# Level-0 cross attention: two elementwise operations of a tile go from VectorE to POOL

## The chip, the cores and the metric
One core of a Trainium2 chip runs the whole program in one launch. The metric is the device time of one execution in microseconds (us), median of the runs. In profiles, PE is TensorE (matmuls; PEld its weight loads), DVE is VectorE, ACT is ScalarE, POOL is GpSimd, SP issues the DMAs. L600 is line 600 of the kernel before.

## The reference
Two layers of cross attention, attention and a feed-forward part on x of 128 x 32 rows of 128 values (float32). Only the first step is touched:

```python
x = x + L0_xattn(ctx_1024, ctx_1024, layernorm(x), mask, W_out, b_out)

q = query.reshape(N, Lq, 16, 8); k = key.reshape(N, Lk, 16, 8); v = values.reshape(N, Lk, 16, 8)
energy = einsum('nqhd,nkhd->nhqk', q, k)            # Lq = 32, Lk = 257
energy = where(mask == 0, -1e+20, energy)
attn = softmax(energy / sqrt(8), axis=3)
out = einsum('nhqk,nkhd->nqhd', attn, v).reshape(N, Lq, 128)
return out @ W_out.T + b_out
```

## The kernel before
The stage works through 32 tiles (NT) of 4 batches each (TB), 128 rows of x a tile. Each engine has its own program of steps, and semaphores tie them together. In step i the work of several tiles is interleaved by hand: the scores of tile i, the softmax and attention of tile i-1, the output of tile i-2, and what tile i+1 will need. DVE, ACT and POOL run four steps in one pass of a hardware loop (`steps`), PE's program is written out in full.

A tile goes this way. PE transposes its context (`context`, L646, in two halves or duos) into the bank pA, and ACT copies it to `ctxT` (L466). PE makes the scores of a duo in pS (`scores`, L671). DVE adds the mask while it evicts them and takes the maxima (`take_scores`, L542, four instructions a batch; `maxima`, L560 to L562). ACT takes the exponentials (L479, four a batch) with their sums. PE transposes the probabilities through pA and pB (`turn`, L682, L686), ACT copies pA (L488) and DVE copies pB (L569), and PE multiplies them with the context (`attend`, L698, into pO). The last key, number 257, is not in these matmuls: its part is added at the end.

The output of a tile is finished two steps later. DVE makes `share` (L577 to L579: one over the sum, and the weight of the last key). POOL spreads it to `spreader` (L443, two instructions of 128x512), PE makes 128x256 of it in pX (`spread_out`, L710), and ACT copies that to `apart` (L494). POOL multiplies its second half with the last key's context: `left_p` (L420). DVE picks each head's rows out of pO (`pick`, L585), and `fold` adds up the picked parts to `raw` (L591). Then `scaled = raw * apart` (L596) and `attnT = scaled + left_p` (L600) follow, both 128x128. PE multiplies `attnT` with the output weights (`project`, L719), and DVE adds the result to x (`add`, L605).

The order of each engine's program in a step matters. POOL: `spreaders(i-2)`, `queries(i+1)`, `left_part(i-2)`, `mask(i+1)` (L436, the mask to float, 128x1028). DVE: `add(i-3)`, `take_left`, scores of batch 0, copy 0, `pick(i-2)`, scores of batch 1, maxima 0, copy 1, scores of batch 2, copy 2, `fold(i-2)`, scores of batch 3, maxima 1, copy 3, `shares(i-1)`. PE ends its step with `left_scores(i+1)` and `project(i-2)`, and begins the next with the first half of `context`, then `scores` of the first duo. ACT begins its step with the copy of that context and goes on with the exponentials of batches 2 and 3 of the tile before.

Both bank pairs that are used here are single: the transposes of context and probabilities share pA, and a new duo of scores waits until DVE has evicted the one before (`banks_free`).

```python
pe.wait_ge(out_ready, n + 1)          # project
need(pe, apart_ready, n + 1)
need(pe, added, n)
nc.tensor.matmul(pX_out, lhsT=attnT[:, s, :], rhs=woutT[:, :], start=True, stop=True).then_inc(projected, 1)
```

Of the kernel before, what the change touches and what calls it, by code (L numbers as in the profile page):

```python
# [10 lines left out]
ALU = mybir.AluOpType  # L11
# [32 lines left out]
def need(eng, sem, value):  # L44

    if not isinstance(value, int) or value > 0:
        eng.wait_ge(sem, value)
# [61 lines left out]
def bcast(ap, axis, n):  # L109

    ap = ap.unsqueeze(axis)
    shape = list(ap.shape)
    shape[axis] = n
    return ap.broadcast_to(shape)
# [181 lines left out]
def l0_cross_attention(nc, env, name):  # L296
# [7 lines left out]
    i = env.i  # L304
    ctx_in, mask_in = i["ctx_1024"], i["mask_Bx1xSxS2_ik1"]
    with ExitStack() as own:
# [29 lines left out]
        apart = sb("a_apart", [P, 2, 2, P])  # L336
        left_p = sb("a_left_p", [P, 2, P])
        probT = sb("a_probT", [P, 2, KC, G * P])
        picked = sb("a_picked", [P, TB, HL, S])
        raw = sb("a_raw", [P, P])  # L340
        scaled = sb("a_scaled", [P, P])
        attnT = sb("a_attnT", [P, 2, P])
# [10 lines left out]
        def prefetch(sp):  # L353
# [3 lines left out]
            for j in range(QUAD):  # L357
# [20 lines left out]
        attended, pick_ready, raw_ready, scaled_ready = sem("a_attended"), sem("a_pick_ready"), sem("a_raw_ready"), sem("a_scaled_ready")  # L378
        share_ready, spreader_ready, spread, apart_ready, leftp_ready = (sem("a_share_ready"), sem("a_spreader_ready"), sem("a_spread"),
                                                                         sem("a_apart_ready"), sem("a_leftp_ready"))  # L380
        out_ready, projected, added = sem("a_out_ready"), sem("a_projected"), sem("a_added")
# [4 lines left out]
        @block.sync  # L386
        def _(sp):
            load_early(sp, env)
            with sp.Fori(1, NQ) as k:
                for j in range(QUAD):  # L390
                    sp.wait_ge(maskf_ready, QUAD * (k - 1) + j + 1)
                    load_mask(sp, QUAD * k + j, j)
                    sp.wait_ge(attended, TB * (QUAD * (k - 1) + j + 1))
                    load_ctx(sp, QUAD * k + j, j)

        def is_tile(n):
            return not isinstance(n, int) or 0 <= n < NT
# [4 lines left out]
        def steps(eng, step, first, last):  # L402

            for i in range(first, QUAD):
                step(i, i % QUAD, i // QUAD)
            with eng.Fori(1, NQ - 1) as k:
                for j in range(QUAD):
                    step(QUAD * k + j, j, k)
            for i in range(NT - QUAD, last + 1):
                step(i, i % QUAD, i // QUAD)  # L410

        @block.gpsimd
        def _(pool):
            env.semaphores.clear_used(pool)

            def left_part(n, s):
                if is_tile(n):
                    pool.wait_ge(apart_ready, n + 1)
                    need(pool, out_ready, n - 1)
                    nc.gpsimd.tensor_tensor(left_p[:, s, :].rearrange("e (b q) -> e b q", b=TB), apart[:, s, 1, :].rearrange("e (b q) -> e b q", b=TB),  # L420
                                            bcast(left_t[:, bass.ds(n * TB, TB)], 2, S), ALU.mult).then_inc(leftp_ready, 1)

            def queries(n, s):
                if is_tile(n):
                    need(pool, scored, DUOS * (n - 1))
                    need(pool, left_scored, n - 1)
                    qt = env.xlnT[:, bass.ds(n * P, P)].rearrange("e (b q) -> e b q", b=TB)
                    nc.gpsimd.tensor_tensor(q_heads[:, s, :, :, :], bcast(qt, 2, HL), bcast(bcast(hlmask[:, :], 1, TB), 3, S), ALU.mult)
                    nc.gpsimd.tensor_copy(left_s[:, s, :, :], left_g[:, bass.ds(n * TB, TB), :]).then_inc(q_ready, 1)

            def mask(n, s, o, k):
                if is_tile(n):
                    pool.wait_ge(mask_here[o], 16 * HL * (k + 1))
                    need(pool, top_ready, DUOS * (n - 1))
                    pool.sem_inc(waited_p, 1)
                    nc.gpsimd.tensor_scalar(mask_f[:, s, :, :], mask_i[:, o, :, :], 0.0, MASKED, ALU.is_equal, ALU.mult).then_inc(maskf_ready, 1)  # L436

            def spreaders(n, s):
                if is_tile(n):
                    pool.wait_ge(share_ready, n + 1)  # L440
                    need(pool, spread, n)
                    for w in range(2):
                        last = nc.gpsimd.tensor_tensor(spreader[:, w, :, :], bcast(share[:, s, w, :], 2, S), bcast(qmask[:, :], 1, BG), ALU.mult)  # L443
                    last.then_inc(spreader_ready, 1)

            def step(i, j, k):
                s, o = j % 2, (j + 1) % 2
                spreaders(i - 2, s)
                queries(i + 1, o)
                left_part(i - 2, s)  # L450
                mask(i + 1, o, (j + 1) % QUAD, k + (j + 1) // QUAD)

            pool.wait_ge(masks_ready, 1)
            pool.wait_ge(leftg_ready, 2)
            steps(pool, step, -1, NT + 1)

        @block.scalar
# [56 lines left out]
        def _(dve):  # L514
# [72 lines left out]
            def fold(n, s):  # L587
                if is_tile(n):
                    dve.wait_ge(pick_ready, n + 1)
                    need(dve, scaled_ready, n)  # L590
                    nc.vector.tensor_reduce(raw[:, :].rearrange("e (b q) -> e b q", b=TB),  # L591
                                            picked[:, :, :, :].rearrange("e b l q -> e b q l"), X, ALU.add).then_inc(raw_ready, 1)
                    dve.wait_ge(apart_ready, n + 1)
                    dve.wait_ge(raw_ready, n + 1)
                    need(dve, out_ready, n)
                    nc.vector.tensor_tensor(scaled[:, :], raw[:, :], apart[:, s, 0, :], ALU.mult).then_inc(scaled_ready, 1)  # L596
                    dve.wait_ge(leftp_ready, n + 1)
                    dve.wait_ge(scaled_ready, n + 1)
                    need(dve, projected, n - 1)
                    nc.vector.tensor_tensor(attnT[:, s, :], scaled[:, :], left_p[:, s, :], ALU.add).then_inc(out_ready, 1)  # L600

            def add(n):
                if is_tile(n):
# [6 lines left out]
            def step(i, j, k):  # L610
                s, o = j % 2, (j + 1) % 2
                add(i - 3)
                take_left(i, s)
                take_scores(i, s, 0, 0)
                copy_turned(i - 1, 0)
                pick(i - 2)
                take_scores(i, s, 0, 1)
                maxima(i, s, 0)
                copy_turned(i - 1, 1)
                take_scores(i, s, 1, 0)  # L620
                copy_turned(i - 1, 2)
                fold(i - 2, s)
                take_scores(i, s, 1, 1)
                maxima(i, s, 1)
                copy_turned(i - 1, 3)
                shares(i - 1, o)
# [2451 lines left out]
```

## Time and profile before

| | |
|---|---|
| median of 3 runs | 1844.62 us (1844.26 to 1848.11) |
| profiled execution, its own time | 1845.79 us |
| span of its instructions | 1843.9 us |
| mean granted clock of PE | 0.879 of full speed |
| busy: PE, DVE, ACT, POOL | 1407.4, 1234.5, 985.4, 608.1 us |

The time of an execution holds the span and what lies around it, here 1.9 us. The busy times are sums over all stages, and the stage of this change fills the span up to some 499 us. The shares of the whole span therefore say little about it, and it has to be read in stretches of its own.

### The profile page before, as it was taken

The numbers are of one execution on the slowest core, as the hardware profiler recorded it, in microseconds if no ns is written. First come the engines' busy times: TensorE is split into PE (matmuls) and PEld (weight loads), VectorE is DVE, ScalarE is ACT, GpSimd is POOL, SyncE is SP. The second block draws the span as 40 slices with busy tenths as digits, with TensorE's granted clock in tenths as the row PEclk, the third lists the DMA queues.
The fourth block names the chain that finished last, engine by engine and source line by source line (L and its number), as shares of the span: only waits on it lengthen the run. The fifth ranks groups of instructions, "written<-read, shape, count | busy, mean of one in ns | idle before, by whom it ended". The sixth has DMA issues, their size and how long they took to land. (4 is left out here: it accounts for less than half of the span.)

```text
span 1843.9 us, 57497 instructions
## 1 busy us (share of the span) xinstructions
PE 1407.4 (76%) x21290; PEld 1069.0 (58%) x21290; DVE 1234.5 (67%) x3816; ACT 985.4 (53%) x2563; POOL 608.1 (33%) x622
## 2 busy tenths in 40 slices
PE   3888898888778727888638999689988953098990
PEld 2666666666565614444416996456657841098980
DVE  5798898989749784576643554646667887166662
ACT  3888888888547316565312552268556742055550
POOL 2455455455112003333114004212106610660606
PEclk7999999999769858899769999789999976599995
DMA  6133233222000400000091111236100003132313
GB/s 160 49 81 85 71 73 92 71 71 60 11 12 2 172 1 1 2 1 1 18 244 42 48 47 44 82 118 184 46 5 2 0 1 96 51 99 58 100 57 91
DMA packets 129312, 112.95 MB, mean 61 GB/s; under 512 B 17832, under 2 KB 118000, under 8 KB 129008
## 3 DMA queue, kind: packets, MB, share of 16 engines
q1 hardware_dynamic: 122992, 97.85, 19.5%
q0 software_dynamic: 6144, 12.60, 2.3%
q8 instruction: 130, 2.13, 0.5%
q14 instruction: 46, 0.38, 0.1%
HBM read 84.17 MB, written 26.25 MB: 60 GB/s over the span
## 5 line engine op out<-in xcount | busy, mean ns | idle before, releaser
L479 ACT ACTIVATE a_prob<-a_prob,a_bias 128x256 f32<-128x256 f32 x512 | 253.1, 498 | 14.4 <-DVE a_score_l L562 14.2
L542 DVE CUSTOM_DVE_ANT_0 a_prob<-a_pS,a_mask_f 128x256 f32<-128x256 f32 x512 | 186.2, 420 | 31.0 <-PE a_pS L671 21.2
L443 POOL TENSOR_TENSOR a_spreader<-a_share,a_qmask 128x512 f32<-128x512 f32 x64 | 65.8, 1048 | 195.7 <-DVE a_share L579 195.7
L436 POOL TENSOR_SCALAR a_mask_f<-a_mask_i 128x1028 f32<-128x1028 int32 x32 | 118.9, 3715 | 5.1 <-issue 2.5
L671 PE MATMUL a_pS<-a_ctxT,a_q_heads 32*32 32x256 f32 x4096 | 99.4, 396 | 24.6 <-DVE a_top L542 12.5
L2118 POOL DMA_INDIRECT f_rows<-f_slots_out,f_slot x64 | 62.8, 980 | 123.7 <-issue 71.4
L682 PE MATMUL a_pA<-ident,a_prob 128*128 128x128 f32 x512 | 95.7, 309 | 7.7 <-ACT a_probT L488 4.8
L682 PEld LDWEIGHTS a_pA<-ident,a_prob 128*128 128x128 f32 x512 | 71.5, 208 | 49.0 <-issue 46.7
L479 ACT ACTIVATION_READ_ACCUMULATOR a_prob<-a_prob,a_bias 128x1 f32 x512 | 97.4, 190 | 0.0
L569 DVE COPY a_probT<-a_pB 128x512 f32<-128x512 f32 x128 | 88.1, 688 | 4.8 <-PE a_pB L686 4.6
L1994 ACT ACTIVATE f_own_gate<-f_gate 128x352 f32 x80 | 39.5, 496 | 91.3 <-PEq L1721 70.4
L686 PE MATMUL a_pB<-ident,a_prob 128*128 128x128 f32 x512 | 84.7, 288 | 2.3 <-DVE a_probT L569 1.6
L698 PE MATMUL a_pO<-a_probT,a_ctx_n 128*32 128x128 f32 x2048 | 84.0, 281 | 0.7 <-issue 0.4
L671 PEld LDWEIGHTS a_pS<-a_ctxT,a_q_heads 32*32 32x32 f32 x4096 | 54.0, 104 | 50.6 <-issue 38.0
L2109 POOL DMA_INDIRECT f_slots_in<-f_rows,f_slot x64 | 63.8, 997 | 52.4 <-DVE f_rows L2289 28.2
L466 ACT ACTIVATE a_ctxT<-a_pA 128x512 f32<-128x512 f32 x64 | 43.1, 674 | 70.1 <-PE a_pA L646 70.1
L488 ACT ACTIVATE a_probT<-a_pA 128x512 f32<-128x512 f32 x128 | 74.4, 581 | 7.3 <-PE a_pA L682 7.0
L2118 POOL DMA_INDIRECT e_y<-e_slots_out,e_slot x32 | 31.5, 983 | 136.3 <-SPq L2151 126.9
L686 PEld LDWEIGHTS a_pB<-ident,a_prob 128*128 128x128 f32 x512 | 73.3, 209 | 3.3 <-DVE a_probT L569 2.2
L2071 PE MATMUL f_pX<-ident,f_rows 128*128 128x128 f32 x80 | 22.7, 283 | 66.9 <-DMA f_rows<-f_slots_in 66.0
L2079 PE MATMUL f_pG<-f_xT,f_own_gate 128*128 128x128 f32 (+1 forms) x480 | 68.9, 281 | 0.0
L2768 POOL TENSOR_TENSOR d_qx<-d_pairsq,d_jmask 128x512 f32<-128x512 f32 x32 | 33.3, 1039 | 107.0 <-DVE d_pairsv L2840 74.7
(526 smaller groups left out, 4101.5 us busy)
## 6 DMA issues: line engine op xcount, KB each, us to landing
a_mask_i<-in_mask_Bx1xSxS_ik SPq DMA_DIRECT2D x128, 128.5 KB, 4.3
a_ctx_n<-in_ctx SPq DMA_DIRECT2D x32, 512.0 KB, 4.4
c_ctx_n<-in_ctx SPq DMA_DIRECT2D x16, 512.0 KB, 4.0
xln<-in_ctx SPq DMA_DIRECT2D x16, 512.0 KB, 3.9
f_slots_in<-zero SPq DMA_DIRECT2D x20, 256.0 KB, 3.2
f_rows<-f_slots_in SPq DMA_DIRECT2D x80, 64.0 KB, 1.8
f_slots_out<-f_res SPq DMA_DIRECT2D x80, 64.0 KB, 1.6
e_slots_in<-zero SPq DMA_DIRECT2D x10, 256.0 KB, 3.2
```

The source lines that it names most:

```text
L436: nc.gpsimd.tensor_scalar(mask_f[:, s, :, :], mask_i[:, o, :, :], 0.0, MASKED, ALU.is_equal, ALU.mult).then_inc(maskf_ready, 1)
L443: last = nc.gpsimd.tensor_tensor(spreader[:, w, :, :], bcast(share[:, s, w, :], 2, S), bcast(qmask[:, :], 1, BG), ALU.mult)
L479: last = nc.scalar.activation(prob[:, s, b, g, :], prob[:, s, b, g, :], ACT.Exp, bias=bias[:, s, m:m + 1], scale=SCALE, accum_out=total[:, ...
L488: nc.scalar.activation(probT[:, b % 2, 0, :], pA[:, :], ACT.Copy).then_inc(probTa_ready, 1)
L542: last = nc.vector.tensor_tensor_reduce(prob[:, s, b, g, :], pS[:, g, e, :], mask_f[:, s, b, 0:KC * P], 1.0, LOWEST, ALU.add, ALU.max, top ...
L569: nc.vector.tensor_copy(probT[:, b % 2, 1, :], pB[:, :]).then_inc(probTb_ready, 1)
L671: last = nc.tensor.matmul(pS[h * S:(h + 1) * S, g, e, :], lhsT=q_heads[r, s, 2 * d + e, h, :], rhs=ctxT[r, s, 2 * d + e, :], start=True, s ...
L682: last = nc.tensor.transpose(pA[:, g * P:(g + 1) * P], prob[:, s, b, g, 0:LEFT:KC], env.ident[:, :])
L686: last = nc.tensor.transpose(pB[:, g * P:(g + 1) * P], prob[:, s, b, g, 1:LEFT:KC], env.ident[:, :])
L698: last = nc.tensor.matmul(pO[g * S:(g + 1) * S, b, :], lhsT=ctx_n[:, j, b, c, g * S:(g + 1) * S], rhs=probT[:, b % 2, c, g * P:(g + 1) * P ...
L2079: last = nc.tensor.matmul(chunks(bank, s)[0:m, c, :], lhsT=w[:, s, at:at + m], rhs=xT[:, s, :], start=True, stop=True)
L2118: pool.indirect_dma_start(y[:, at, k, :], None, r.slots_out[q][:, :], bass.IndirectOffsetOnAxis(r.slot[:, q, k, t:t + 1], 0)).then_inc(fet ...
```

## The change
`scaled` and `attnT` are issued on POOL in a new function `combine`, the last one in POOL's step, and leave `fold` on DVE. Their operands, shapes, values and order are the same. The wait of `scaled` for the `attnT` before it falls away, since both are now in order on POOL behind waits. `fold` keeps its wait that the `scaled` of the tile before has been taken.

```diff
+            def combine(n, s):
+                if is_tile(n):
+                    pool.wait_ge(apart_ready, n + 1)
+                    pool.wait_ge(raw_ready, n + 1)
+                    nc.gpsimd.tensor_tensor(scaled[:, :], raw[:, :], apart[:, s, 0, :], ALU.mult).then_inc(scaled_ready, 1)
+                    pool.wait_ge(leftp_ready, n + 1)
+                    pool.wait_ge(scaled_ready, n + 1)
+                    need(pool, projected, n - 1)
+                    nc.gpsimd.tensor_tensor(attnT[:, s, :], scaled[:, :], left_p[:, s, :], ALU.add).then_inc(out_ready, 1)
+
             def step(i, j, k):
                 s, o = j % 2, (j + 1) % 2
                 spreaders(i - 2, s)
                 queries(i + 1, o)
                 left_part(i - 2, s)
                 mask(i + 1, o, (j + 1) % QUAD, k + (j + 1) // QUAD)
+                combine(i - 2, s)
...
                     nc.vector.tensor_reduce(raw[:, :].rearrange("e (b q) -> e b q", b=TB),
                                             picked[:, :, :, :].rearrange("e b l q -> e b q l"), X, ALU.add).then_inc(raw_ready, 1)
-                    dve.wait_ge(apart_ready, n + 1)
-                    dve.wait_ge(raw_ready, n + 1)
-                    need(dve, out_ready, n)
-                    nc.vector.tensor_tensor(scaled[:, :], raw[:, :], apart[:, s, 0, :], ALU.mult).then_inc(scaled_ready, 1)
-                    dve.wait_ge(leftp_ready, n + 1)
-                    dve.wait_ge(scaled_ready, n + 1)
-                    need(dve, projected, n - 1)
-                    nc.vector.tensor_tensor(attnT[:, s, :], scaled[:, :], left_p[:, s, :], ALU.add).then_inc(out_ready, 1)
```

## Rows read from the trace of the kernel before

**Rows 1.** Busy time by stretch, 100.0 to 443.9 us.
```profile
core 0: us, PE busy (x) PEld busy (x) DVE busy (x) ACT busy (x) POOL busy (x), PEclk, DMA share, GB/s
...
100.00:443.90 343.90, 306.93 (x6955) 229.34 (x6956) 311.32 (x1287) 287.00 (x989) 178.54 (x148) 1.00 0.31 76
```

**Rows 2.** Timeline of POOL: start, length, operation, idle before and its releaser.
```profile
119.89 2.06 POOL L443 TENSOR_TENSOR a_spreader<-a_share,a_qmask 128x512 f32<-128x512 f32 x2 [5.74 <-DVE a_share L579]
...
123.72 0.40 POOL L420 TENSOR_TENSOR a_left_p<-a_apart,a_left_t 128x128 f32<-128x128 f32 x1 [0.64 <-ACT a_apart L494]
124.20 3.71 POOL L436 TENSOR_SCALAR a_mask_f<-a_mask_i 128x1028 f32<-128x1028 int32 x1
...
147.44 2.06 POOL L443 TENSOR_TENSOR a_spreader<-a_share,a_qmask 128x512 f32<-128x512 f32 x2 [5.81 <-DVE a_share L579]
161.85 2.06 POOL L443 TENSOR_TENSOR a_spreader<-a_share,a_qmask 128x512 f32<-128x512 f32 x2 [6.29 <-DVE a_share L579]
...
454.32 2.06 POOL L443 TENSOR_TENSOR a_spreader<-a_share,a_qmask 128x512 f32<-128x512 f32 x2 [5.77 <-DVE a_share L579]
```

**Rows 3.** Waits, 100 to 450 us: waiter, releaser, sum, times, longest.
```profile
ACT a_ctxT L466 <- PE a_pA L646: 49.5, 50, 1.6
...
DVE a_prob L542 <- PE a_pS L671: 11.8, 24, 1.0
```

**Rows 4.** Timeline of DVE, the end of one step.
```profile
128.57 1.06 DVE L591 TENSOR_REDUCE a_raw<-a_picked 128x128 f32<-128x512 f32 x1
...
130.10 0.29 DVE L600 TENSOR_TENSOR a_attnT<-a_scaled,a_left_p 128x128 f32<-128x128 f32 x1
130.32 0.42 DVE L542 CUSTOM_DVE_ANT_0 a_prob<-a_pS,a_mask_f 128x256 f32<-128x256 f32 x1
...
133.36 0.17 DVE L579 TENSOR_TENSOR a_share<-a_score_l,a_share 128x16 f32<-128x16 f32 x1
```

**Rows 5.** Timeline of PE, the same step.
```profile
122.00 0.65 PE L710 MATMUL a_pX<-a_spreader,a_lhead 128*32 128x128 f32 x16 [0.46 <-POOL a_spreader L443]
...
124.31 0.66 PE L646 MATMUL a_pA<-ident,a_ctx_n 128*128 128x128 f32 x4
...
130.45 0.49 PE L719 MATMUL a_pX<-a_woutT,a_attnT 128*128 128x128 f32 x2
```

**Rows 6.** Timeline of ACT, the same step, and a later `context` of PE.
```profile
118.64 0.51 ACT L479 ACTIVATE a_prob<-a_prob,a_bias 128x256 f32<-128x256 f32 x1 [0.30 <-DVE a_score_l L562]
...
123.43 0.58 ACT L488 ACTIVATE a_probT<-a_pA 128x512 f32<-128x512 f32 x1
...
131.41 0.62 ACT L466 ACTIVATE a_ctxT<-a_pA 128x512 f32<-128x512 f32 x1 [0.83 <-PE a_pA L646]
...
333.79 0.58 ACT L488 ACTIVATE a_probT<-a_pA 128x512 f32<-128x512 f32 x1
...
334.43 0.66 PE L646 MATMUL a_pA<-ident,a_ctx_n 128*128 128x128 f32 x4 [0.36 <-ACT a_probT L488]
```

**Rows 7.** Timeline of DVE and PE, a step after the loop branch.
```profile
147.10 0.17 DVE L579 TENSOR_TENSOR a_share<-a_score_l,a_share 128x16 f32<-128x16 f32 x1
...
153.07 1.48 PE L671 MATMUL a_pS<-a_ctxT,a_q_heads 32*32 32x256 f32 x64 [0.25 <-DVE a_top L542]
...
156.72 1.05 DVE L591 TENSOR_REDUCE a_raw<-a_picked 128x128 f32<-128x512 f32 x1
```

**Rows 8.** POOL's two-input operations: ns least/median/most; two rows of its timeline.
```profile
L420 POOL TENSOR_TENSOR a_left_p<-a_apart,a_left_t x32: 398/399/502, 66.8 to 496.4; 128x128 f32<-128x128 f32 x32
...
L1339 POOL TENSOR_TENSOR b_mix<-b_mix,b_parts x24: 1259/1266/1275, 739.8 to 896.3; 128x512 f32<-128x512 f32 x24
...
704.32 1.47 POOL L1318 TENSOR_TENSOR b_squares<-b_vT 128x512 f32<-128x512 f32 x1
...
893.48 4.08 POOL L1339 TENSOR_TENSOR b_mix<-b_mix,b_parts 128x512 f32<-128x512 f32 x3 [12.26 <-DVE b_parts L1477]
```

**Rows 9.** Timeline of POOL and DVE at the last tile.
```profile
496.43 0.50 POOL L420 TENSOR_TENSOR a_left_p<-a_apart,a_left_t 128x128 f32<-128x128 f32 x1 [1.66 <-ACT a_apart L494]
496.96 0.29 DVE L600 TENSOR_TENSOR a_attnT<-a_scaled,a_left_p 128x128 f32<-128x128 f32 x1 [0.29 <-POOL a_left_p L420]
```

## Prediction
> **What bounds the kernel now.** The change touches only the level-0 cross attention, so I first look at that stage by itself: the busy time of each engine in the stretch from 100.0 to 443.9 us [rows 1]. VectorE (DVE) leads with 311.3 of 343.9 us, TensorE (PE) is close behind with 306.9 (matmul records overlap a little, so it is not quite that full), ScalarE (ACT) has 287.0, POOL has 178.5. The granted clock is 1.00 there, so no term below depends on a clock level. DVE loses work in this change and POOL, with half its time idle, gets it; the question is which loop of waits sets the step.
>
> The start of the spreaders marks each step of POOL [rows 2]. From 119.89 to 454.32 there are 24 periods: 5 of some 14.37 us (147.44 to 161.85 is one; each is the step after DVE's loop branch), one of 14.86, and 18 that average 13.76. These 13.76 us I follow through one step, 119.89 to 133.62.
>
> The table of waits for the stretch says where engines stand idle for one another [rows 3]: ACT waits 49.5 us for the transposes of the context (`context`, L646), the largest wait of a nearly full engine, and DVE 11.8 us for scores. The loop of today is then read off the DVE and PE timelines [rows 4, 5]. The shares of a tile end on DVE at 133.53 (133.36 + 0.17); 0.09 later POOL begins the spreaders, 2.06 us; 0.05 later PE begins `spread_out`. One step earlier the same point is 122.00. From there PE runs without a gap to the second `context`, 124.31, and 5.32 us later `raw` ends on DVE (scores, their eviction, the copy, the fold: 128.57 + 1.06 = 129.63). From `raw` to the end of the shares it is 3.90 us of unbroken DVE work. Sum: 0.09 + 2.06 + 0.05 + 2.31 + 5.32 + 3.90 = 13.73, the whole period. So DVE's `scaled` and `attnT` are on the path that sets the step.
>
> There is a second loop, and it is a little shorter [rows 4 to 6]. `raw` end 129.63, `attnT`, `project` on PE at 130.45 (0.82 after `raw`), the first `context` of the next step behind it, ACT's copy of it at 131.41 (0.96 after `project`), 0.62 long, and then ACT's exponentials. Those run with the copies without a gap from 118.64 to 124.01 (123.43 + 0.58) in the step before: 5.37. The second `context` needs the bank that this last copy frees; where PE did wait for that, it began 0.06 after the copy (333.79 + 0.58 to 334.43). Then 5.32 to `raw` again. Sum without the first term: 0.96 + 0.62 + 5.37 + 0.06 + 5.32 = 12.33; with 0.82 it is 13.15. That is 0.6 below the period, and it shows as slack: at 118.64 the exponentials wait 0.30 for DVE's maxima, although the context copy is done.
>
> **The change, part by part.**
> *Removed from DVE.* `attnT` takes 0.29, `scaled` and the waits lie between it and `raw`, and the next eviction begins at 130.32, which is 0.69 after `raw` [rows 4]. Without the two it can start some 0.07 before the recorded end of the reduction, as that eviction does against `attnT` (130.10 + 0.29 = 130.39). So DVE gets 0.76 us back in each step, between `raw` and the shares, and the first loop falls to 13.73 - 0.76 = 12.97.
>
> *Added to POOL.* Two 128x128 TENSOR_TENSORs, a wait for `raw`, and a wait of POOL for itself between the two. No such pair is in the trace, so call c the time from the end of `raw` to the start of `project` and bound its parts. (1) DVE to POOL: 0.09 as for the spreaders; 0.17 after a loop branch (147.27 to 147.44) [rows 2, 7]. (2) One instruction: `left_p` has the size, 0.399, at most 0.502 [rows 8], but one of its operands is a repeated one; `b_mix`, whose two operands are both full, takes 1.266 for 128x512 where the spreaders take 1.03. Taking the fixed part of POOL from left_p and spreaders ((1.03 - 0.40)/384 a column, 0.19 fixed), a full pair is 0.19 + (1.27 - 0.19)/4 = 0.46. I take 0.45, with 0.40 and 0.50 as bounds. (3) POOL waiting for POOL: three `b_mix` that each wait for the one before last 4.08 together, (4.08 - 3 x 1.266)/2 = 0.14 between them [rows 8]. I take 0.15; the lower end is 0.08, the gap between `left_p` and the mask, which do not wait for each other (123.72 + 0.40 to 124.20) [rows 2], and the upper one 0.17, as in (1). (4) POOL to PE: 0.05 as for `spread_out`. So c = 0.09 + 0.45 + 0.15 + 0.45 + 0.05 = 1.19; bounds 0.09 + 0.40 + 0.08 + 0.40 + 0.05 = 1.02 and 0.17 + 0.50 + 0.17 + 0.50 + 0.06 = 1.40. With it in place of 0.82 the second loop is 12.33 + 1.19 = 13.52 (13.35 to 13.73).
>
> *Queue on POOL.* POOL's order becomes spreaders, queries, left part, mask, combine. The mask ends at 124.20 + 3.71 = 127.91, 1.7 us before `raw`, so it does not hold the combine. Behind the combine are the next spreaders: they become ready 3.90 - 0.76 = 3.14 after `raw`, the combine is over after 1.14. So no wait is handed on there. On PE the waiting `project` has the first `context` and the scores of the next tile behind it, and ACT waits for that context: this is the second loop, already priced. The way from `project` over those scores and PE's own work to `spread_out` leaves out ACT's 5.37 and is the shorter one: PE waits 0.46 for the spreaders there today [rows 5].
>
> *No DMA moves*, and fold's guard on `scaled` is a step old when it is asked, so it costs nothing under the cover of a whole step; were that cover gone, the fold would wait out the part of c that is over, at most 1.4 us a step.
>
> *The step after the loop branch.* DVE's branch sits between shares and the next tile. Shares end 147.27, second scores begin 153.07 (5.80), `raw` ends 157.77 (4.70) [rows 7]. With the 3.90 that is 14.40, today's long period. After the change: 3.14 + 5.80 + 4.70 = 13.64, still over the second loop's 13.52, so these five gain all of 0.73 (14.37 to 13.64).
>
> *The last tile.* Today `scaled` on DVE runs beside `left_p` on POOL, and `attnT` ends at 497.25 [rows 9]. On POOL they stand in a row behind `left_p` (ends 496.93): 496.93 + 0.10 + 0.45 + 0.15 + 0.45 = 498.08, 0.8 later. Some 0.5 come back because the shares of that tile are no longer behind two operations of the tile before. Net a loss of 0.3.
>
> *Sum.* 18 x (13.76 - 13.52) = 4.3; 5 x 0.73 = 3.65; less 0.3: 7.65 us, 0.4%. The first four steps and the odd one of 14.86 I leave as they are. The profiled execution took 1845.8 us (span 1843.9 and 1.9 around it), 1.2 above the median of the runs, so 1838.1 against its own time and 1837 against the median. With c at its bounds: 1.02 gives 18 x 0.41 = 7.4, 3.65, less 0.3 = 10.7 (1834); 1.40 gives 18 x 0.03 = 0.5, 5 x 0.64 = 3.2, less 0.3 = 3.4 (1841).
>
> **The rivals.** The measurement of this kernel can't tell less than 0.2%, 3.7 us, from no change.
>
> *All of DVE's time comes back.* If `project` did not hold ACT, every step would give 0.76: 23 x 0.76 = 17.5 us, 1827. For it: DVE is the fullest engine, and its 0.76 lie on the loop that sets the period. Against: the second loop is only 0.6 shorter today, and the change lengthens it.
>
> *POOL costs twice what DVE costs.* DVE takes 0.29 for each operation; at double, 0.59, c = 0.09 + 0.59 + 0.15 + 0.59 + 0.05 = 1.47. The second loop is then 13.80: 18 x -0.04 = -0.7, 5 x 0.57 = 2.85, less 0.3: 1.85 us gained, 1843, no change that can be told. Against it stands `left_p`, 0.40 beside 0.29, a ratio of 1.4 at this size; for it, the 1.27 of `b_mix` shows that POOL's price depends on the operands. Between c = 1.39 and 1.71 the change ends within 3.7 us on either side. The Trainium skill has this as a rule (GPSIMD Engine Reference, section 4.1, Engine selection): elementwise work with two inputs belongs on VectorE, as GPSIMD is about 2x slower at it. By that rule the time is this rival's; the row on `left_p` does not agree at this size.
>
> *The path through POOL is longer than what DVE gives back (slower).* Place: the two operations run just as DVE begins four evictions. One POOL row of a later stage is much longer than others of its size: 1.47 for 128x512, where the spreaders take 1.03, a factor 1.43 [rows 2, 8]. Were each operation 0.50 x 1.43 = 0.72 and both waits at their upper ends, c = 0.17 + 0.72 + 0.17 + 0.72 + 0.06 = 1.84, the second loop 14.17: 18 x -0.41 = -7.4, 5 x 0.20 = 1.0, less 0.3: 6.7 slower, 1851. It decides from c = 1.71 up. Against it: the 32 `left_p` run beside the same kind of evictions, and their median is 0.399 beside a least of 0.398 [rows 8].
>
> **How the numbers follow.** The forecast (c up to 1.39) 0.58; all of DVE's time 0.05; POOL at double, no change 0.25; slower 0.12. Faster 0.63, same 0.25, slower 0.12. The forecast's own range is 1834 to 1841; to leave out no more than 2 in 10 it has to take in the no-change case, up to 1846; the low end stays at 1834, less half a microsecond for the spread of the runs.
>
> **What would show it.** Right: the two new rows on POOL at 0.40 to 0.50, `project` 1.0 to 1.4 after `raw`, normal periods near 13.5 and the long ones near 13.6; ACT's exponentials no longer wait for DVE's maxima, they follow the context copy at once; DVE idle more, ahead of the second scores. Wrong: periods near 13.0 (the loop through `project` did not bind), or operations on POOL over 0.6 with periods of 13.8 and more; also a mask that is still running when `raw` ends, which would put 3.7 us of POOL into the path.

## The result, and the profile after

| | before | after |
|---|---|---|
| median of 4 runs each, same chip | 1845.17 us (1844.26 to 1848.11) | 1862.58 us (1860.62 to 1864.75) |
| ratio, 95% interval | | 1.0091 [1.0079, 1.0104] |
| span of the profiled execution | 1843.9 us | 1858.7 us |

The change makes the kernel 17 us slower. First the stretch of [rows 1] in the kernel after, with the same columns:

```profile
100.00:443.90 343.90, 297.26 (x6510) 219.43 (x6511) 286.41 (x1155) 268.98 (x930) 189.56 (x186) 0.96 0.30 73
```

DVE did give up work, but PE and ACT did less in the same time too, and the granted clock is no longer 1.00. So something stands still. The periods between the spreaders say where. Before, 24 of them were sorted into 18 normal ones, 5 behind DVE's loop branch and one odd one; the same 24 tiles after, and the periods at either end (31 in all):

| sum of periods, us | before | after | difference |
|---|---|---|---|
| first 4 | 58.1 | 57.4 | -0.7 |
| 18 normal | 247.7 (mean 13.76) | 245.0 (mean 13.61, median 13.56) | -2.7 |
| 5 behind the branch | 71.8 (mean 14.37) | 96.9 (mean 19.39) | +25.1 |
| the odd one | 14.9 | 13.6 | -1.3 |
| last 3 | 38.4 | 34.8 | -3.6 |

Everything became shorter but five steps, and these grew by 5.0 us each. POOL's timeline of the kernel after shows two normal steps with the two new rows and then such a step (145.82 to 165.35); it answers to [rows 2]:

```profile
128.78 0.46 POOL L450 TENSOR_TENSOR a_scaled<-a_raw,a_apart 128x128 f32<-128x128 f32 x1 [1.62 <-DVE a_raw L602]
...
129.37 0.46 POOL L454 TENSOR_TENSOR a_attnT<-a_scaled,a_left_p 128x128 f32<-128x128 f32 x1
131.84 2.06 POOL L443 TENSOR_TENSOR a_spreader<-a_share,a_qmask 128x512 f32<-128x512 f32 x2 [2.00 <-DVE a_share L590]
...
142.69 0.45 POOL L450 TENSOR_TENSOR a_scaled<-a_raw,a_apart 128x128 f32<-128x128 f32 x1 [1.67 <-DVE a_raw L602]
143.28 0.46 POOL L454 TENSOR_TENSOR a_attnT<-a_scaled,a_left_p 128x128 f32<-128x128 f32 x1
145.82 2.06 POOL L443 TENSOR_TENSOR a_spreader<-a_share,a_qmask 128x512 f32<-128x512 f32 x2 [2.09 <-DVE a_share L590]
165.35 2.06 POOL L443 TENSOR_TENSOR a_spreader<-a_share,a_qmask 128x512 f32<-128x512 f32 x2 [2.01 <-DVE a_share L590]
```

DVE's timeline of the same stretch, which answers to [rows 4, 7]. Ahead of line 608 DVE's loop jumps back to its head (`add`, line 608, is the first operation of the next pass):

```profile
141.46 1.08 DVE L602 TENSOR_REDUCE a_raw<-a_picked 128x128 f32<-128x512 f32 x1
...
145.49 0.17 DVE L590 TENSOR_TENSOR a_share<-a_score_l,a_share 128x16 f32<-128x16 f32 x1
150.78 0.29 DVE L608 TENSOR_TENSOR x<-a_pX,x 128x128 f32 x1 [5.12 <-issue]
...
161.08 1.07 DVE L602 TENSOR_REDUCE a_raw<-a_picked 128x128 f32<-128x512 f32 x1
```

Before, the row at the same place was this:

```profile
147.81 0.29 DVE L605 TENSOR_TENSOR x<-a_pX,x 128x128 f32 x1 [0.54 <-issue]
```

The releaser is "issue": DVE waits for no semaphore. The only data `add` needs are those of `project`, and PE's timeline of the kernel after [rows 5, 7] has that done at 144.28, while DVE stands until 150.78. What depends on DVE then waits in its turn:

```profile
143.79 0.49 PE L722 MATMUL a_pX<-a_woutT,a_attnT 128*128 128x128 f32 x2 [0.58 <-POOL a_attnT L454]
...
151.66 1.08 PE L713 MATMUL a_pX<-a_spreader,a_lhead 128*32 128x128 f32 x16 [3.79 <-DVE a_score_l L563]
152.67 1.13 PE L685 MATMUL a_pA<-ident,a_prob 128*128 128x128 f32 x4
...
156.98 1.93 PE L674 MATMUL a_pS<-a_ctxT,a_q_heads 32*32 32x256 f32 x64
```

The table of waits of the kernel after, from 100 to 470 us (waiter, releaser, sum, times, longest), has the five stalls and two of their followers beside the two pairs of [rows 3]:

```profile
ACT a_ctxT L477 <- PE a_pA L649: 61.1, 50, 3.1
...
DVE x L608 <- issue: 26.5, 5, 6.0
DVE a_prob L553 <- PE a_pS L674: 21.9, 41, 2.6
...
PE a_pX L713 <- DVE a_score_l L563: 19.8, 5, 4.7
...
ACT a_apart L505 <- PE a_pX L713: 14.6, 5, 3.7
```

In the kernel before, DVE's wait at this place was 2.4 us in its five times. The 24.1 us more are the 25.1 of the table above but for 1 us. In the page's section on the DMA queues (packets, MB, share) one line has other packets, that of q14, one of two queues that bring instructions (the other, q8, has 130 packets and 2.13 MB in both). Before, and then after:

```profile
q14 instruction: 46, 0.38, 0.1%
```

```profile
q14 instruction: 71, 0.58, 0.1%
```

That is 25 packets more, five for each of five stalls, of 8 KB each (0.20 MB / 25), which is 128 instructions of 64 bytes in the compiled program. They come with the jumps: from 200 to 300 us, with two jumps in each kernel, q14 moves no packet before and 9 after.

### The profile page after: what moved, and what is told of

It reads as the page before. It is cut to its first block and busy times, and to the rows that moved or that the text cites. A ratio compares the mean times of both kernels' runs of the same rounds, so it can differ in the third digit from the quotient of the medians.

```text
span 1858.7 us, 57497 instructions
## 1 busy us (share of the span) xinstructions
PE 1412.8 (76%) x21290; PEld 1071.6 (58%) x21290; DVE 1225.4 (66%) x3752; ACT 984.5 (53%) x2563; POOL 638.2 (34%) x686
## 3 DMA queue, kind: packets, MB, share of 16 engines
q8 instruction: 130, 2.13, 0.5%
```

## The experiments

The theory after this reading, called FETCH: the two operations left the code of the first tiles as well, so 8 instructions fewer stand ahead of DVE's loop (338 in place of 346, counted in the compiled program). The loop moved up across the edge of a block of code, now reaches over one block more, and is fetched anew at every jump. The rivals: POOL's longer program (POOL CODE), and the moved work itself (HANDOVER: attnT or scaled on POOL hold up the branch step). The instruments are waits that are already satisfied: two of them are one instruction in the compiled program and change no data.

**8 instructions put back ahead of DVE's loop.**
```diff
+            for _ in range(16):
+                dve.wait_ge(masks_ready, 1)
             steps(dve, step, 0, NT + 3)
```


> The changed kernel with 8 instructions more on DVE ahead of the stage's first step (16 waits on a semaphore that is already there, two in an instruction), as many as the change took away from that place. Theory FETCH: the 5 to 6 us at DVE's loop branch are instruction fetch; taking 8 instructions out ahead of the loop moved the loop's head back over the edge of a fetch block, so that the loop no longer stays loaded. Then the idle before the first instruction after the branch falls from 5.1 to 6.0 us back to about 0.5, the five long periods from 18.1 to 20.4 us to about 13.6 to 13.9, the others stay at 13.56, and the time is 1837 (1834 to 1841). Theory HANDOVER: DVE waits there for a result that now comes over POOL (the add of a tile, behind project); then the 8 instructions change nothing: 1862, periods as in the changed kernel. Theory POOL CODE: the longer loop on POOL is what is fetched; nothing changes either, 1862.

Measured: 1832.94 us (1831.80 to 1834.71), ratio to before 0.9937 [0.9921, 0.9954]; that is 1 us below the range expected. The five branch steps take 13.50 to 13.57, q14 has 47 packets. DVE's timeline at the branch:

```profile
144.05 0.18 DVE L590 TENSOR_TENSOR a_share<-a_score_l,a_share 128x16 f32<-128x16 f32 x1
144.75 0.29 DVE L608 TENSOR_TENSOR x<-a_pX,x 128x128 f32 x1 [0.52 <-issue]
```

0.52 in place of 5.12. All of the moved work is still on POOL, so neither it nor POOL's code causes the stall. The same kernel run again, on the chip of the last experiment below:

> The changed kernel with 8 satisfied-wait instructions on DVE ahead of the stage, once more, on the same chip as the version with scaled split by tile: 1832 to 1834 by both theories, no stall at the branch.

Measured: 1832.38 us (1830.72 to 1832.89), ratio 0.9931 [0.9917, 0.9945].

**The stall without the change: 56 instructions ahead of DVE's loop in the kernel before.** The same edit as above with 112 waits; no work is moved.

> The kernel before with 56 instructions more on DVE ahead of the stage's first step (112 waits that are already met), nothing else changed. Theory FETCH: the loop's head then lies some 56 to 63 instructions into a block of 128, and its 334 instructions reach into a fourth block; the loop no longer stays loaded, DVE stands 5 to 6 us at each branch, the five long periods grow from 14.4 to 19 to 21 us, some 25 to 30 fetches are added to the instruction queue that had 46 packets, and the time is 1845 + 25 = 1870 (1863 to 1876). Theories HANDOVER and POOL CODE: nothing moved to POOL, so 1845, or a microsecond or two more for the extra instructions.

Measured: 1864.84 us (1862.50 to 1867.78), ratio 1.0110 [1.0093, 1.0127]. The branch steps take 17.66 to 19.23, most of the normal ones stay at 13.72 to 13.77 (the one just ahead of each branch step grew from 13.83 to 14.15), q14 has 72 packets. DVE's row behind the branch is

```profile
151.04 0.29 DVE L605 TENSOR_TENSOR x<-a_pX,x 128x128 f32 x1 [3.22 <-issue]
```

From 100 to 470 us this gap grows by 12.8 us (2.4 to 15.2, five times), DVE's other idle time ahead of the scores' eviction by 5.3 (for PE) and 2.8 ("issue"), together about the 20.6 by which the five steps grow. So the place of the code alone, with no work moved, makes a loss of this kind, here 18.8 us between the medians.

**POOL's code grown without the change.** As many instructions more on POOL as `combine` adds for a tile, behind the mask:
```diff
+            def same_size(n):
+                if is_tile(n):
+                    for _ in range(8):
+                        pool.wait_ge(masks_ready, 1)
...
                 mask(i + 1, o, (j + 1) % QUAD, k + (j + 1) // QUAD)
+                same_size(i - 2)
```


> The kernel before with POOL's code as long as the change made it (4 instructions more for a tile, waits that are already met, behind the mask), and no work moved. Theory POOL CODE: DVE or POOL stand at the loop branch as in the changed kernel, 1845 + 20 to 25 = 1868. Theories FETCH (on DVE) and HANDOVER: 1845, same as before.

Measured: 1849.21 us (1847.25 to 1850.82), ratio 1.0019 [1.0008, 1.0030]. There is no stall (46 packets, branch steps 14.46 to 14.58), so POOL CODE falls. Three in four normal steps are 0.17 longer, though: the spreaders start 0.27 after the shares (105.38 to 105.65) and not 0.09. Why POOL answers later here than in all the other kernels stays open; the kernel after, with as much code, has 0.09 (131.75 to 131.84).

**attnT alone on POOL**, scaled left on DVE, and 4 instructions ahead so that the loop begins where it did before:
```diff
-                    nc.gpsimd.tensor_tensor(scaled[:, :], raw[:, :], apart[:, s, 0, :], ALU.mult).then_inc(scaled_ready, 1)
...
+                    nc.vector.tensor_tensor(scaled[:, :], raw[:, :], apart[:, s, 0, :], ALU.mult).then_inc(scaled_ready, 1)
```


> Half of the change: scaled stays on DVE, attnT alone goes to POOL, and 4 instructions on DVE ahead of the first step keep the loop's head where it was. By the two loops of the prediction: DVE gets 0.38 us back, first loop 13.73 - 0.38 = 13.35; from raw to project 0.09 + 0.29 + 0.09 + 0.46 + 0.05 = 0.98, second loop 12.33 + 0.98 = 13.31 and, with what the changed kernel showed (13.56 at 1.59 from raw's end to project where the branch does not disturb), not over 13.4. Theory FETCH: normal periods 13.3 to 13.45, long ones about 14.0, 1845 - 18 x 0.37 - 5 x 0.37 = 1836 to 1837 (1833 to 1840). HANDOVER: about 5 us at each branch, 1855 to 1862.

Measured: 1834.57 us (1833.27 to 1837.85), ratio 0.9948 [0.9932, 0.9965]; no stall, normal steps mostly 13.36, branch steps 13.93 to 14.05. Against both moved (13.56 and 13.54), the path from `raw` to `project` is shorter and DVE's own path longer, each where the two-loop picture has it: the first sets the normal step, the second the step behind the branch.

**Where the edge lies: 4 instructions ahead in the changed kernel** (8 waits in the first edit).

> The changed kernel with 4 satisfied-wait instructions on DVE ahead of the stage (the kernel with 8 of them ran in 1832.9, the one with none in 1862.6); the calculation is the same. FETCH WITH AN EDGE: code comes in blocks, and either all five branches stall or none does, by which side of an edge the loop's head lies on: a time within 3 us of 1833 or within 3 us of 1862.6, nothing between, and 46 or 47 against some 71 instruction packets; the two are about even. PADDING HELPS BY DEGREES (each instruction ahead gives DVE's fetch more time): half of the gain, near 1848, with branch steps near 16.5.

Measured: 1831.71 us in one run, branch steps 13.51 to 13.63, 46 packets. Nothing between: the edge is at most 4 instructions behind the changed kernel's loop head.

**How far apart the edges are: 128 instructions ahead** (256 waits).

> The changed kernel with 128 satisfied-wait instructions on DVE ahead of the stage; the calculation is the same. FETCH IN BLOCKS OF 128 INSTRUCTIONS (8.3 KB to a packet of the instruction queue is about 128 instructions of 64 bytes): 128 more put the head back on the same place within a block as in the changed kernel, so the five branch steps stall again, 17.5 to 20.5 us each, some 71 packets or a few more, a time of 1860 to 1868 (128 more instructions cost a few us of their own where they are not covered). MORE PADDING IS BETTER (or the place in the code does not matter, only that something stands ahead): as with 8, 1833 to 1836, branch steps near 13.55.

Measured: 1875.73 us in one run, branch steps 19.88 to 20.93, 72 packets. The stall is back as expected; the time is above the 1868 expected at most: the first spreaders come 5.3 us later than in the kernel after, and some 4 us of the rest lie behind this stage. DVE's waits from 100 to 470 us show the five stalls again:

```profile
DVE x L608 <- issue: 30.6, 5, 6.6
```

More code ahead is not better; the runs fit one rule, that what counts is where the head lies within 128 instructions. Put together, with the loop's place counted in the compiled program:

| kernel | ahead of the loop | in the loop | branch step, us (mean of 5) | q14 packets |
|---|---|---|---|---|
| before | 346 | 336 | 14.37 | 46 |
| before, 56 ahead | 402 | 336 | 18.49 | 72 |
| after | 338 | 320 | 19.39 | 71 |
| after, 4 ahead | 342 | 320 | 13.56 | 46 |
| after, 8 ahead | 346 | 320 | 13.54 | 47 |
| after, 128 ahead | 466 | 320 | 20.40 | 72 |
| attnT alone | 346 | 328 | 13.98 | 46 |
| scaled by tile (below) | 346 | 326 | 13.47 | 46 |

With an edge between 339 and 342 and one every 128 from there, the loop touches four blocks of 128 in the three kernels that stall and three in the others. The edge itself was not seen in a trace; it is worked out from these runs.

The stall is described in the Trainium skill (Runtime: NRT & Kernel Launch, section Instruction fetch mechanics): a taken branch whose target is outside the two pages at hand stops the engine until that page has been fetched. The trace agrees, at 5.0 to 6.0 us for a jump in the kernel after. The page gives blocks of 256 instructions. With two blocks of 256, this edge would leave the kernels with 128 ahead and with 56 ahead free of stalls, and both stall; so here the measurement decides for 128, the size of q14's packets. The other queue, q8, moves 2.13 MB in 130 packets, 16 KB each, in every kernel of the study, so 128 is shown for q14's blocks alone.

**A version meant to beat both: scaled on POOL only for the tile behind the branch**, on DVE for the other three, 4 instructions ahead.
```diff
...
-                    pool.wait_ge(raw_ready, n + 1)
-                    nc.gpsimd.tensor_tensor(scaled[:, :], raw[:, :], apart[:, s, 0, :], ALU.mult).then_inc(scaled_ready, 1)
+                    if j == 0:
...
+                        pool.wait_ge(raw_ready, n + 1)
+                        nc.gpsimd.tensor_tensor(scaled[:, :], raw[:, :], apart[:, s, 0, :], ALU.mult).then_inc(scaled_ready, 1)
...
+                    if j != 0:
...
+                        nc.vector.tensor_tensor(scaled[:, :], raw[:, :], apart[:, s, 0, :], ALU.mult).then_inc(scaled_ready, 1)
```


> attnT on POOL for every tile, scaled on POOL only for the tile behind DVE's loop branch (one in four) and on DVE for the other three, with 4 instructions ahead on DVE, so that its loop stands where it stood in the runs without stalls; the calculation is the same. TWO LOOPS, each step limited by the longer: normal steps 13.36 as where only attnT moved, the step behind the branch 13.55 as where both moved, so 15 x 0.2 = 3 us under the kernel with both moved: 1829 to 1831, and 5 x 0.45 = 2.3 under the one with attnT alone. RIVAL, the first steps and the last ones decide between those two kernels: no better than 1832.5 to 1835.

Measured: 1835.84 us (1830.72 to 1837.63), ratio 0.9946 [0.9932, 0.9960]. Both expectations were too low, and it is 3.5 us slower than the kernel with both moved on the same chip. The branch step is 13.47 as hoped, but the one behind it rose to 13.97 and took the gain back; the first four periods (58.1 against 56.3) and the last three (37.2 against 35.0) are longer too. Its rows, POOL's, PE's and ACT's timelines in that order, for the branch tile and the step behind it (146.48 to 160.02 to 173.98):

```profile
157.56 0.46 POOL L455 TENSOR_TENSOR a_attnT<-a_scaled,a_left_p 128x128 f32<-128x128 f32 x1
...
173.98 2.06 POOL L443 TENSOR_TENSOR a_spreader<-a_share,a_qmask 128x512 f32<-128x512 f32 x2 [2.63 <-DVE a_share L591]
```

```profile
158.07 0.49 PE L730 MATMUL a_pX<-a_woutT,a_attnT 128*128 128x128 f32 x2 [0.59 <-POOL a_attnT L455]
...
165.05 0.66 PE L657 MATMUL a_pA<-ident,a_ctx_n 128*128 128x128 f32 x4 [0.54 <-ACT a_probT L500]
```

```profile
159.03 0.73 ACT L478 ACTIVATE a_ctxT<-a_pA 128x512 f32<-128x512 f32 x1 [1.59 <-PE a_pA L657]
```

The longer way through POOL delays `project`, the context and ACT's copy (159.03), and only in the next step does PE wait 0.54 for the bank that ACT then frees late: the second loop is paid one step after the tile that lengthens it. With both moved, PE waits at this place in the normal steps (first run with 8 ahead), and in the version split by tile in one step of four:

```profile
190.08 0.66 PE L651 MATMUL a_pA<-ident,a_ctx_n 128*128 128x128 f32 x4 [0.53 <-ACT a_probT L499]
```

The best kernel of the study is the changed one with its loop back in place: 1832.4 us, 0.7% under the kernel before and some 30 us under the change as it stands (the single run with 4 ahead, 1831.7, is no different).

## Why the prediction was wrong, point by point

The forecast was 1837.0 us with a range up to 1846; 1862.6 came. **The step that failed** is "The step after the loop branch". It took the 5.80 us from the shares' end to the second scores [rows 7] over unchanged and so had the five branch steps at 13.64, a gain of 3.65. In the kernel after that part is 156.98 - 145.66 = 11.32: the jump stalls DVE. The two parts behind it are 5.17 (scores to the end of `raw` at 162.15; 4.70 was taken) and 3.12 (`raw` to shares; 3.14 was predicted). In the first run with 8 ahead, with all the work moved and no stall, the same three parts are 5.78, 4.73 and 3.13, together the forecast's 13.64. So what failed is that one term: the price of the jump was read as a property of the jump; it was one of the code's place, which the edit changed. None of the rivals had it. The slower rival came out in sign, not in cause: it needed c of 1.71 or more.

The 5.17 goes with PE's clock: after the stall PE runs at its lower clock level for a while. The scores alone take 1.93 us at 156.98, against 1.48 in [rows 7], which is 0.45 of the 0.47. Busy time of the stretches 148 to 152 and 152 to 157 us, kernel after and then the one with 8 ahead (columns as in [rows 1]):

```profile
148.00:152.00 4.00, 0.34 (x8) 0.38 (x12) 0.99 (x4) 2.04 (x9) 1.02 (x2) 0.88 0.69 183
152.00:157.00 5.00, 4.93 (x47) 3.07 (x39) 4.81 (x22) 0.98 (x2) 3.39 (x2) 0.50 0.36 71
```

```profile
148.00:152.00 4.00, 3.76 (x92) 2.60 (x93) 3.75 (x14) 3.01 (x12) 2.78 (x2) 1.00 0.98 241
152.00:157.00 5.00, 4.27 (x100) 3.53 (x114) 4.86 (x22) 4.04 (x16) 2.25 (x3) 1.00 0.07 15
```

A granted 0.50 is 1.2 GHz. PE was busy 0.34 of the 4 us from 148 to 152, in which the clock began to fall, against 3.76 in the kernel without the stall. The transposes at 152.67, which take 1.13, lie in the stretch at 0.50.

**The price of the path through POOL held.** From the rows at 141.46 to 143.79 above: 0.15 to POOL, 0.45, 0.14 between the two, 0.46, 0.05 to PE: c = 1.25, where 1.19 was forecast with bounds 1.02 and 1.40. It is 1.24 to 1.27 in 29 of the 32 tiles; in the tile at 128.78 PE comes to `project` 0.39 after `attnT` and c is 1.59. The part that was most off is the first, 0.15 and not 0.09. All 32 instructions of each kind, with the mean in ns behind the bar, next to `left_p` [rows 8]:

```profile
L450 POOL TENSOR_TENSOR a_scaled<-a_raw,a_apart 128x128 f32<-128x128 f32 x32 | 14.7, 459 | 70.1 <-DVE a_raw L602 70.1
L454 POOL TENSOR_TENSOR a_attnT<-a_scaled,a_left_p 128x128 f32<-128x128 f32 x32 | 14.5, 455 | 4.3
L420 POOL TENSOR_TENSOR a_left_p<-a_apart,a_left_t 128x128 f32<-128x128 f32 x32 | 12.8, 400 | 65.7 <-ACT a_apart L505 65.7
```

The working by columns gave 0.46 for a pair of full operands, and that is what it is; at 0.46 beside DVE's 0.29 the factor is 1.6. The Trainium skill's rule (GPSIMD Engine Reference, section 4.1, Engine selection), about 2x, is nearer to these two rows than to `left_p`, but c by it (1.47) is 0.2 too long here.

**The second loop set the normal step, as said.** 12.33 + 1.25 = 13.58, measured 13.56 (median). The exponentials follow the context copy at once, as ACT's timeline of the kernel after shows, against the 0.30 of [rows 6]:

```profile
137.89 0.73 ACT L477 ACTIVATE a_ctxT<-a_pA 128x512 f32<-128x512 f32 x1 [0.75 <-PE a_pA L649]
138.48 0.50 ACT L490 ACTIVATE a_prob<-a_prob,a_bias 128x256 f32<-128x256 f32 x1
```

The tables of waits from 100 to 470 us say the same of all steps: the exponentials wait for DVE 9.4 us in 24 times before and not at all after, and PE's `context` waits for ACT's last copy 0.4 us once before and 10.6 us in 20 times after.

As a sum the term was too large: 18 x 0.24 = 4.3 was forecast, and 2.7 came (3.0 and 3.2 in the two runs with 8 ahead). Some 0.7 of the difference is 18 times the 0.04 by which 13.56 is above 13.52; the rest is that the step ahead of each branch step stays at 13.65, and one of them at 13.98.

**The branch step without the stall** is 13.54 between spreaders: 4.1 us gained, not 3.65. From shares to shares it takes 13.58 to 13.66, the 13.64 of the forecast. The forecast set this against 14.37, which is between spreaders; from shares to shares the five steps before took 14.39 to 14.53, as `raw` to shares is 3.98 to 3.99 in them and not the 3.90 of the normal step.

**The last tile was right by itself and wrong in its surroundings.** The three operations do stand in a row on POOL:

```profile
511.88 0.40 POOL L420 TENSOR_TENSOR a_left_p<-a_apart,a_left_t 128x128 f32<-128x128 f32 x1 [1.23 <-ACT a_apart L505]
512.24 0.45 POOL L450 TENSOR_TENSOR a_scaled<-a_raw,a_apart 128x128 f32<-128x128 f32 x1
512.82 0.45 POOL L454 TENSOR_TENSOR a_attnT<-a_scaled,a_left_p 128x128 f32<-128x128 f32 x1
```

From the start of the last spreaders to the end of the last `attnT` it is 4.67 (508.60 to 513.27), before 4.53, a loss of 0.1, where 0.3 was forecast. But the last three periods are 3.4 to 3.6 shorter where both operations moved for every tile, which the prediction did not have. The clock goes with them. Before, and then with 8 ahead, the 15 us that hold the last context of each:

```profile
470.00:485.00 15.00, 11.85 (x199) 8.42 (x196) 12.09 (x47) 12.08 (x48) 2.88 (x4) 0.87 0.01 3
```

```profile
456.00:471.00 15.00, 13.03 (x268) 9.47 (x267) 13.72 (x60) 12.22 (x45) 3.96 (x6) 1.00 0.02 5
```

Before, PE there waited 1.57 us for DVE, and its transposes took 1.06 to 1.13 in place of 0.64 to 0.74 for the next 6 us; with 8 ahead the same wait is 0.38 and the rate holds:

```profile
481.08 1.13 PE L686 MATMUL a_pB<-ident,a_prob 128*128 128x128 f32 x4 [1.57 <-DVE a_probT L569]
```

```profile
469.80 0.74 PE L691 MATMUL a_pB<-ident,a_prob 128*128 128x128 f32 x4 [0.38 <-DVE a_probT L580]
```

In the version split by tile the clock fell again (0.76 from 474 to 485 us), and the last three periods took 37.2 and not 35.0. What shortens the end is not shown. The wait of 1.57 and the clock go together in the rows, but no run changed the wait alone, and with 8 ahead PE waits 1.39 for POOL a little later (ahead of 472.50) without losing its rate. Nor does all of it need moved work: in the kernel before with 56 instructions ahead the last three periods are 36.3 against 38.4.

**The sum.** With the stall gone, the profile gives some 14 us in the periods of the first run with 8 ahead: 3.4 in the first four steps (1.9 in the second run), 3.0 in the normal ones, 4.1 behind the branch, 3.4 at the end. Of these the forecast had the two in the middle, 7.95 against 7.1 measured, left out the first steps, and had the end with the wrong sign (-0.3). The 13 us by which the kernel with 8 ahead beats the one before therefore do not bear out the forecast's sum: about half of them lie in the first and the last steps. As it was made, the change has 25.1 us more in the five branch steps against 8.3 less in all the other periods (0.7 + 2.7 + 1.3 + 3.6), 16.8 in the stage; between the medians it is 17.4.

## What to carry to other kernels

An edit that adds or takes instructions ahead of a loop, or in it, also moves the loop in the engine's code; where a loop jumps, look at the first operation behind the jump for idle time that ends with "issue" and at the packets of the instruction queue, before and after. Before an idea is given up because it measured slower, put a few satisfied waits ahead of the loop and time it again: here 4 or 8 instructions turned +17 us into -13, and 128 did not. Price the moved operation by rows of the engine it moves to with the same kinds of operands; that part of the work was sound.

## What the runs showed of the hardware

- A loop of 320 to 336 instructions on DVE ran without a fetch and with 0.5 us at its jump where, by the count above, it touches three blocks of 128 instructions. Where it touches four it idled 2.9 to 6.6 us in one gap, with five packets of 8 KB a jump. Four instructions ahead (338 against 342) make the difference. Why it is five packets and not four was not separated.
- Behind a DVE stall of 5 us the granted clock of PE was 0.50 for 5 us; the stretch from the second scores to `raw`, which begins at its end, took 5.17 in place of 4.70.
- POOL's 128x128 product or sum of two full operands takes 0.46 us, its product with one repeated operand 0.40; DVE's of two full operands takes 0.29.
